# Layer 2 with its last 512 rows as two groups of 256

**Profile.** How to read it: one execution, slowest core, us unless ns; L and a number is a source line. 1 busy time by engine, 2 the same in 40 slices (tenths; PEclk the granted TensorE clock), 3 DMA queues, 4 the chain that set the end, 5 groups by cost and what they waited for, 6 DMA issues and landing times.

```text
span 3306.4 us, 44525 instructions
## 1 busy us (share of the span) xinstructions
PE 3149.7 (95%) x14016; PEld 1877.9 (57%) x14016; DVE 2830.2 (86%) x2872; ACT 2523.5 (76%) x2988; POOL 791.0 (24%) x604
## 2 busy tenths in 40 slices
PE   4999999999999999999999999999999999999975
PEld 4655565556555655656555555555555555565422
DVE  7988888888888888850289999999999999999987
ACT  5899999999999999974566666666666666666643
POOL 5400000000000000000034443344444444344445
PEclk7999999999999999999999999999999999999978
DMA  7566666666666666646555555555555555555300
GB/s 225 162 203 201 193 203 193 195 191 204 192 194 192 205 194 201 199 147 204 167 168 168 159 172 167 163 161 167 173 160 168 159 171 173 160 154 171 96 7 10
DMA packets 310914, 561.18 MB, mean 170 GB/s; under 512 B 12105, under 2 KB 46418, under 8 KB 310738
## 3 DMA queue, kind: packets, MB, share of 16 engines
q1 hardware_dynamic: 310738, 559.07, 57.1%
HBM read 550.64 MB, written 8.39 MB: 169 GB/s over the span
## 4 chain that ended last, share of the span: by engine, by line
PE 40%; issue 22%; ACT 18%; DVE 12%; POOL 6%; SPq 1%; DMA 1%; DVEq 1%; ACTq 0%; POOLq 0%
PE ps_layer L469 13%; PE ps_layer L1129 10%; ACT edge L274 7%; ACT edge L268 7%; PE ps_layer L457 6%; PE ps_layer L1115 6%; POOL y L770 5%; DVE hs L1064 4%; DVE hc L1074 2%; ACT edge L260 2%; DVE conv L991 1%; DVE adj_slot L336 1%; PE ps_layer L1172 1%; PE ps_layer L1188 1%; PE ps_layer L1199 1%
## 5 line engine op out<-in xcount | busy, mean ns | idle before, releaser
L934 ACT ACTIVATE whole<-ps_layer 128x512 f32<-128x512 f32 x1024 | 555.4, 593 | 603.0 <-PE ps_layer L1115 602.5
L469 PE MATMUL ps_layer<-edge,msg 128*128 128x512 f32 x2048 | 938.1, 602 | 34.7 <-DVE yt L348 33.3
L1129 PE MATMUL ps_layer<-whole,h 128*128 128x512 f32 x2048 | 968.6, 595 | 0.0
L770 POOL TENSOR_TENSOR y<-y,hc 128x1024 f32<-128x1024 f32 x224 | 529.4, 2363 | 861.0 <-DVE hc L1074 860.6
L342 DVE SCALAR_TENSOR_TENSOR edge<-edge 128x2048 f32<-128x2048 f32 x256 | 599.9, 2343 | 155.4 <-ACT edge L274 155.2
L1064 DVE TENSOR_TENSOR_SCAN hs<-da,state,ps_layer 128x512 f32<-128x512 f32 x512 | 625.6, 1263 | 3.5 <-ACT da L918 3.5
L469 PEld LDWEIGHTS ps_layer<-edge,msg 128*128 128x128 f32 x2048 | 375.7, 193 | 419.2 <-issue 417.6
L336 DVE SCALAR_TENSOR_TENSOR adj_slot<-adj_slot 128x2048 f32<-128x2048 f32 x256 | 590.5, 2307 | 17.4 <-DMA adj_slot<-in_adj_dram 16.3
L1115 PEld LDWEIGHTS ps_layer<-ident,adj_slot 128*128 128x128 f32 x4096 | 479.7, 141 | 209.7 <-issue 182.8
L457 PEld LDWEIGHTS ps_layer<-ident,adj_slot 128*128 128x128 f32 x4096 | 465.3, 142 | 179.4 <-issue 87.3
L268 ACT ACTIVATE edge<-ps_layer 128x1024 f32<-128x1024 f32 x512 | 515.1, 1099 | 38.7 <-PE ps_layer L457 37.9
(11 more groups left out here) (106 smaller groups left out, 1712.3 us busy)
## 6 DMA issues: line engine op xcount, KB each, us to landing
adj_slot<-in_adj_dram SPq DMA_DIRECT2D x512, 1024.0 KB, 5.3
x_both<-in_x_dram SPq DMA_DIRECT2D x16, 256.0 KB, 6.2
out_dram<-x_both SPq DMA_DIRECT2D x16, 256.0 KB, 6.1
og<-out_dram SPq DMA_DIRECT2D x16, 256.0 KB, 6.1
out_dram<-og SPq DMA_DIRECT2D x16, 256.0 KB, 6.0
b_bc<-in_L_gnn_B_dram SPq DMA_DIRECT2D x1, 512.0 KB, 15.6
w_in_sb<-in_L_gnn_w_in_dram SPq DMA_DIRECT2D x1, 256.0 KB
w_out_sb<-in_L_gnn_w_out_dram SPq DMA_DIRECT2D x1, 128.0 KB
```

The costliest lines, as they stand in the source:

```text
L469: ins = nc.tensor.matmul(acc, msg[:, j, :], edge[:, k % EDGES, b * GR:(b + 1) * GR], start=(j == 0), stop=(j == N // P - 1))
L770: nc.gpsimd.tensor_tensor(v, v, hc[:, k % 2], ALU.add).then_inc(y_added, 1)
L934: nc.scalar.activation(whole[:, k % 2, b, :], bank(b % 2), ACT.Identity).then_inc(kept, 1)
L1129: ins = nc.tensor.matmul(acc, h2[:, j, :], whole[:, k % 2, b, :], start=first, stop=last)
```

**Old kernel.**

| what | value |
|---|---|
| time, median of 3 runs | 3311.54 us (3301.76 to 3317.57) |
| the profiled execution | 3308.16 us, span 3306.4 us |
| PE (TensorE) busy | 3149.7 us, 95% of the span |
| DVE (VectorE) busy | 2830.2 us, 86% |
| ACT (ScalarE) busy | 2523.5 us, 76% |
| POOL (GpSimd) busy | 791.0 us, 24% |
| mean granted TensorE clock | 0.977 |

**Reference program.**

```python
# layer 1: x = x + weights(adj) @ (relu(layernorm(x)) @ W + B)
# layer 2, with h = relu(layernorm(x)):
h = relu(adj @ h @ gcn_w + gcn_b)
h = (h - mean) * rsqrt(var + EPS) * ln_g + ln_b
xc, z = split(h @ w_in)                      # 256 channels each
u  = silu(causal_conv_4_taps(xc))
dt, B, C = parts of u @ w_xp                 # dt = softplus(... @ w_dt + b_dt)
# scan along all 8192 rows, 16 states per channel:
#   state = exp(dt*A) * state + dt*B*u ;  y = state @ C
y = (y + u * D_skip) * silu(z)
out = x + y @ w_out
```

**Patch.** The number of row blocks in a group becomes a function of the group. Groups 0 to 14 keep 512 rows, and groups 15 and 16 have 256 each. All bounds of the stages and all counts that name the last group use `G2 = 17` instead of `G = 16`, so the tail begins at iteration 17 and the last iteration is 19; the hardware loop stays as it is. Tiles keep their size; instructions of the short groups work on the first 256 columns, or on two blocks of 128 rows.

```diff
+G2 = G + 1
...
+    def width(g):
+        return GR // 2 if isinstance(g, int) and g >= G - 1 else GR
+
+    def blocks(g):
+        return width(g) // P
+
+    def rows_of(v, all_groups, g):
+        if isinstance(g, int) and g >= G - 1:
+            first = GR * (G - 1) + (g - G + 1) * width(g)
+            return v[first:first + width(g)].rearrange("(r p) c -> p r c", p=P)
+        return all_groups[g]
...
-        for g in range(G - 1, G + 3):
+        for g in range(G - 1, G2 + 3):
             body(g, g % 2)
...
-        return not isinstance(g, int) or g < G
+        return not isinstance(g, int) or g < G2
...
-        return isinstance(g, int) and g >= G
+        return isinstance(g, int) and g >= G2
...
-            for r in range(RB):
+            for r in range(blocks(g)):
                 ins = nc.tensor.transpose(bank(b % 2)[:, r * P:(r + 1) * P],
...
-            ins = nc.tensor.matmul(acc, h2[:, j, :], whole[:, k % 2, b, :], start=first, stop=last)
+            ins = nc.tensor.matmul(acc[:, 0:w], h2[:, j, :], whole[:, k % 2, b, 0:w], start=first, stop=last)
...
             for h in range(H):
-                nc.vector.tensor_tensor(dbu(k)[h], dtu[:, par, h, :], b_ps[b], ALU.mult).then_inc(dbu_ready, 1)
+                nc.vector.tensor_tensor(dbu(k)[h][:, 0:w], dtu[:, par, h, 0:w], b_ps[b][:, 0:w], ALU.mult).then_inc(dbu_ready, 1)
...
-                nc.vector.tensor_tensor_scan(hs[:, b, h, :], da[:, b, h, :], dbu(k)[h],
+                nc.vector.tensor_tensor_scan(hs[:, b, h, 0:w], da[:, b, h, 0:w], dbu(k)[h][:, 0:w],
                                              state[:, k, h:h + 1], ALU.mult, ALU.add).then_inc(scanned, 1)
...
```

More of the change, by code:

```diff
@@ L754, in body @@
                     after(sp, og_kept, 16 * (g - 2))
-                    sp.dma_start(og[:, :, :], out_v[g - 2]).then_inc(x1g_here, 16)
+                    sp.dma_start(og[:, 0:blocks(g - 2), :], rows_of(out, out_v, g - 2)).then_inc(x1g_here, 16)
         walk(body, sp)
-        sp.wait_ge(og_kept, 16 * G)
+        sp.wait_ge(og_kept, 16 * G2)
     def gpsimd(pool):
@@ L763, in add_item @@
             m = K * (g - 2) + k
-            v = y[:, par]
+            w = width(g - 2)
+            v = y[:, par, :, 0:w]
             pool.wait_ge(hc_ready, m + 1)
@@ L776, in tail_item @@
             pool.wait_ge(scanned, H * (m + 1))
-            pool.wait_ge(c_kept, m + 1 - K * (G - 2))
-            pool.wait_ge(mm_done, K * G)
+            w = width(g - 2)
+            pool.wait_ge(c_kept, m + 1 - K * (G2 - 2))
+            pool.wait_ge(mm_done, K * G2)
             pool.wait_ge(y_added, m - 1)
-            nc.gpsimd.tensor_tensor(tail_hc[:, k % 2], hs[:, k % 2],
-                                    tail_c[:, k % 2:k % 2 + 1, :].to_broadcast([P, H, GR]),
+            nc.gpsimd.tensor_tensor(tail_hc[:, k % 2, :, 0:w], hs[:, k % 2, :, 0:w],
+                                    tail_c[:, k % 2:k % 2 + 1, 0:w].to_broadcast([P, H, w]),
                                     ALU.mult).then_inc(hc_ready, 1)
-            nc.gpsimd.tensor_copy(state[:, k, :], hs[:, k % 2, :, GR - 1]).then_inc(state_kept, 1)
+            nc.gpsimd.tensor_copy(state[:, k, :], hs[:, k % 2, :, w - 1]).then_inc(state_kept, 1)
         def body(g, par):
@@ L797, in body @@
                     after(pool, dt_ready, g - 1)
-                    last = xc[:, :, GR:GR + HIST]
+                    last = xc[:, :, width(g - 2):width(g - 2) + HIST]
                     nc.gpsimd.tensor_tensor(xc[:, :, 0:HIST], last, ones3, ALU.mult).then_inc(hist_ready, 1)
@@ L806, in body @@
                 if k == 0 and final_in(g) and not tail(g - 1):
-                    v = y[:, 1 - par]
+                    v = y[:, 1 - par, :, 0:width(g - 3)]
                     pool.wait_ge(y_added, K * (g - 2))
                     pool.wait_ge(sz_ready, g - 2)
-                    nc.gpsimd.tensor_tensor(v, v, sz[:, 1 - par], ALU.mult).then_inc(y_gated, 1)
+                    nc.gpsimd.tensor_tensor(v, v, sz[:, 1 - par, :, 0:width(g - 3)], ALU.mult).then_inc(y_gated, 1)
                 if k == 12 and prep_in(g):
@@ L815, in body @@
                     after(pool, out_ps, g - 2)
+                    w = width(g - 1)
                     for h in range(H):
-                        nc.gpsimd.tensor_tensor(y[:, 1 - par, h, :], u[:, h, :],
-                                                d_sb[:, h:h + 1].to_broadcast([P, GR]), ALU.mult
+                        nc.gpsimd.tensor_tensor(y[:, 1 - par, h, 0:w], u[:, h, 0:w],
+                                                d_sb[:, h:h + 1].to_broadcast([P, w]), ALU.mult
                                                 ).then_inc(y_start, 1)
@@ L834, in invert @@
             act.wait_ge(a_own, A_OWN * (g - 1) + n + step)
+            v = sig[:, :, 0:width(g - 1)]
             if step == 0:
-                nc.scalar.activation(sig[:, :, :], sig[:, :, :], ACT.Ln, bias=1.0).then_inc(a_own, 1)
+                nc.scalar.activation(v, v, ACT.Ln, bias=1.0).then_inc(a_own, 1)
             else:
-                nc.scalar.activation(sig[:, :, :], sig[:, :, :], ACT.Exp, scale=-1.0).then_inc(ready, 1)
+                nc.scalar.activation(v, v, ACT.Exp, scale=-1.0).then_inc(ready, 1)
         def prep_first(g, par, k):
+            w = width(g - 1)
             if k == 1:
@@ L865, in prep_last @@
                 after(act, xz_ps, 4 * (g - 1))
-                nc.scalar.activation(ht[:, :], misc, ACT.Identity, scale=ln_g_sb[:, 0:1], bias=ln_b_sb[:, 0:1]
+                nc.scalar.activation(ht[:, 0:w], misc[:, 0:w], ACT.Identity, scale=ln_g_sb[:, 0:1], bias=ln_b_sb[:, 0:1]
                                      ).then_inc(ht_ready, 1)
@@ L875, in prep_last @@
                     after(act, dt_ready, g - 1)
-                dst = xc[:, q, HIST:] if q < H else zr[:, q - H, :]
-                nc.scalar.activation(dst, misc, ACT.Identity).then_inc(xz_ready, 1)
+                dst = xc[:, q, HIST:HIST + w] if q < H else zr[:, q - H, 0:w]
+                nc.scalar.activation(dst, misc[:, 0:w], ACT.Identity).then_inc(xz_ready, 1)
             if k in (7, 8):
@@ L882, in prep_last @@
                 after(act, dt_ready, g - 1)
-                exp_minus(sig[:, h, :], conv[:, h, :])
+                exp_minus(sig[:, h, 0:w], conv[:, h, 0:w])
             if k == 8:
@@ L888, in prep_last @@
                 act.wait_ge(xz_ready, 4 * g)
-                exp_minus(sig[:, :, :], zr[:, :, :])
+                exp_minus(sig[:, :, 0:w], zr[:, :, 0:w])
             if k == 11:
@@ L916, in rates @@
                 act.wait_ge(dt_ready, g - 1)
+            w = width(g - 2)
             for h in range(H):
-                nc.scalar.activation(da[:, k % 2, h, :], dt[:, par, h, :], ACT.Exp,
+                nc.scalar.activation(da[:, k % 2, h, 0:w], dt[:, par, h, 0:w], ACT.Exp,
                                      scale=a_sb[:, h, k:k + 1]).then_inc(da_ready, 1)
@@ L933, in body @@
                         act.wait_ge(turned, JB * (K * g + k) + b + 1)
-                        nc.scalar.activation(whole[:, k % 2, b, :], bank(b % 2), ACT.Identity).then_inc(kept, 1)
+                        nc.scalar.activation(whole[:, k % 2, b, 0:width(g)], bank(b % 2)[:, 0:width(g)], ACT.Identity
+                                             ).then_inc(kept, 1)
                     if b == 1 and prep_in(g):
@@ L943, in body @@
                         act.wait_ge(c_here, m + 1)
-                        act.wait_ge(mm_done, K * G)
+                        act.wait_ge(mm_done, K * G2)
                         act.wait_ge(hc_ready, m - 1)
-                        nc.scalar.activation(tail_c[:, k % 2, :], c_ps[k % 2], ACT.Identity).then_inc(c_kept, 1)
+                        w = width(g - 2)
+                        nc.scalar.activation(tail_c[:, k % 2, 0:w], c_ps[k % 2][:, 0:w], ACT.Identity).then_inc(c_kept, 1)
                 if isinstance(g, int) and (g, k) == (0, 1):
@@ L961, in prep @@
             o = OWN * (g - 1)
+            w = width(g - 1)
             if (k, last) == (3, False):
                 dve.wait_ge(gcn_relu, g)
-                for r in range(RB):
+                for r in range(blocks(g - 1)):
                     ins = nc.vector.bn_stats(stats[:, r, :], hn[:, r, :])
@@ L1009, in prep @@
                 after(dve, y_gated, g - 2)
-                nc.vector.tensor_tensor(sz[:, 1 - par], zr[:, :, :], sig[:, :, :], ALU.mult).then_inc(sz_ready, 1)
+                nc.vector.tensor_tensor(sz[:, 1 - par, :, 0:w], zr[:, :, 0:w], sig[:, :, 0:w], ALU.mult).then_inc(sz_ready, 1)
             if (k, last) == (11, False):
-                full, parts = misc[0:3 * BC, :], bcs[:, 1 - par, :]
+                full, parts = misc[0:3 * BC, 0:w], bcs[:, 1 - par, 0:w]
                 dve.wait_ge(xp_ps, g)
                 after(dve, c_here, K * (g - 2))
-                nc.vector.tensor_copy(dtr[3 * BC:3 * BC + RANK, :], misc[3 * BC:3 * BC + RANK, :]
```

(66 more changed lines are left out.)

44 lines of the change are left out of this document (22 added, 22 removed).

**Forecast.** TensorE was taken to bound iterations with a full product, VectorE the drain; 100 + 92 + 66 + 36 + 9 = 303 us against 294 gave about 9 us slower, 3321 us, 8 in 10 between 3298 and 3342.

**After the run.** The edit cost 0.53% of the run time.

The changed kernel takes 3328.97 us (3325.57 to 3334.04, 6 runs) against 3313.47 us (3301.76 to 3317.86, 6 runs): the ratio is 1.0053, with a 95% interval of 1.0036 to 1.0071. By the medians it is slower by 15.5 us, by the interval by 12 to 24 us. The profiled executions differ by 21.2 us in their spans (3327.6 and 3306.4 us); that of the kernel before took 3308.16 us, 5 us less than its median, so the loss in the profiles is a few us larger than that of the medians.

What follows compares the result with a forecast made beforehand.

Steps and rivals of the forecast that it cites:

- the shorter drain is paid for by one more iteration: End of the kernel: one more iteration at VectorE's pace outweighs the shorter drain, about 9 us slower.
- Product halved, so TensorE stops binding: Last two product iterations: PE stops binding, VectorE shrinks less; the first takes 100 us by VectorE's busy time.
- Iteration 16, predicted at 92 us: Second iteration with half a product: 16 items of group 14 make 82 us, half a preparation with waits 10.
- VectorE takes over 19.5 us of multiplies: Group 14's states, no longer in the tail: VectorE multiplies by C instead of GpSimd, 16 x 1.22 us.
- The two half drains: After the product: half group with states and preparation 66 us, half-width states of the last 36, end 9.
- window of 120 us: Kernel before, after the product: one group's preparation and states together, PE busy 78 of 120 us.
- its last stretch: Kernel before, from the start of the last product iteration: 106 + 120 + 59 + 9 = 294 us.
- the 106 us of the window: Kernel before, one iteration with layer 2's product: TensorE sets the pace, PE busy 105.25 us, VectorE 100.62.
- The sum for the changed kernel, 303 us: Changed kernel, same last stretch: 100 + 92 + 66 + 36 + 9 = 303 us against 294.
- The strongest way to faster: Last stretch: preparation waits scale with width, iterations run at VectorE's bare work, 272 us, giving 3290 us; faster by over 0.5%: 0.13.

**Why the prediction was right: the added iteration is not paid for.**

The prediction said 3321 us, 9 us slower, within half a per cent of before, with a range of 3298 to 3342 us. The median was 3328.97 us, slower by 15.5 us, inside the range. Whether the loss stays within half a per cent isn't decided: the ratio is 1.0053, with an interval of 1.0036 to 1.0071. The direction was right, and so was the reason in the main: the shorter drain is paid for by one more iteration. VectorE's pace was shown for iteration 16, which now has half a product and half a preparation; the half-wide iteration 17 behind it was held more by hand-overs between the engines.

**The main cause.** The split adds an iteration of 58.05 us, half a preparation and half the states, and nothing gives back as much. Counted from one preparation's last VectorE instruction to the next, iteration 15 gains 0.5 us, iteration 16 gains 2.0, and the drain of the last group, now half as wide, gains 34.8 (80.8 to 46.0 us, with the boundary in front of it). That leaves a loss of 20.7 us in the profiled executions. Iterations 15 and 16 give so little because VectorE's own work is as long as they are, and a half-wide item takes it 1.94 us where a whole one takes 3.54. From iteration 15 to the end VectorE's busy time rose from 251.4 to 275.1 us while its waits went from 30.7 to 27.7.

**Product halved, so TensorE stops binding: true, and worth nothing.** The prediction said that TensorE sets the pace with a full product and that iteration 15 would then take 100 us instead of 106. Both engines set it. With half the product iteration 15 took 103.51 instead of 104.04 us; with VectorE's multiply by C nearly left out and the full product, 104.06; with both cut, 87.06, and the kernel 3295.51.

**Iteration 16, predicted at 92 us, was 95.28**, at VectorE's pace as said: with the multiply by C nearly left out in it alone, it fell to 80.59 us and the kernel to 3312.84 us.

**VectorE takes over 19.5 us of multiplies: true by the rows, but not the loss.** The prediction charged them to iteration 16 and did not look at what they replace. With the old 16 groups and only group 14's multiplies by C moved to VectorE, the kernel took 3309.0 us, not slower than the 3313.2 beside it: iteration 16 grew by 6.1 us and the boundary behind it, where VectorE had waited for the sum in PSUM, became 7.0 us shorter. So the loss belongs to the split. In the changed kernel, moving the half group's multiplies of iteration 17 to VectorE as well left the time at 3330.06 us.

**The two half drains, predicted at 66, 36 and 9 us, were 63.3, 32.85 and 7.87.** That hand-overs would not halve was right: with 6.8 us of VectorE's work taken out of the added iteration it became only 2.2 us shorter. That 66 came so near is partly luck. It is half of a window of 120 us that was too long, and 6 us for hand-overs; iteration 16 of the kernel before with its boundary is 106.8 us, and 63.3 is 9.9 us more than half of that.

**The term that was mis-sized is the one of the kernel before.** The prediction summed its last stretch to 294 us; cut on VectorE it is 282.2. The window of 120 us began at 3118 us, but both engines were still at iteration 15: TensorE's last multiplies of the product began at 3127.48, and VectorE ended the iteration at 3128.29. So 10 us were counted twice, and the 106 us of the window taken for an iteration were 104.04 for this one. The sum for the changed kernel, 303 us, was right to the measured 302.9, with errors of up to 3.5 us in its terms that cancel. So the profile's loss was 20.7 us where 9 were forecast; with 282 in place of 294 the same sum would have said about 3332 us. The strongest way to faster, VectorE at its bare work for 272 us, was out of reach, since VectorE's busy time alone was 275.1.

**What is open.** How the loss divides between extra work and waits depends on the path: against the run with 16 groups and group 14's multiplies on VectorE, the changed kernel had 14.7 us more of work and 6.6 us more of waits; with the half group's multiplies on VectorE too, it had 21.3 us more of work (about 11 of them these multiplies) and 1.1 us less of waits, at the same time. Of the work, two half items in place of a whole one make 5.4 us over a group; the rest wasn't divided up. TensorE's clock was never varied by itself: over iteration 17 its mean granted clock was 0.71, and 0.50 at the start, where VectorE's longest wait in it, 3.20 us, was, so part of that iteration may be the clock's. And iteration 16 of the kernel before took 97.32 us in one execution and 93.60 in another, so the sizes by iteration are good to a few us only. A split into other widths wasn't tried.

**What to carry to other kernels.**

Before splitting the last group of a pipeline, ask whether the engine that works through the drain is idle in the iterations that get shorter; here it was not. Cut the trace at the same instruction of that engine, not where another engine ends, and add its busy time over the whole stretch: here 251 of 282 us, which left 31 us to win and 24 us of new work to pay. Relieving an engine that is busy for 99% of an iteration can still be worth nothing, if a second one needs the same length, as here in iteration 15.

**What the runs showed of the hardware.**

In the tail path, where GpSimd multiplies the states by C, some of VectorE's instructions with two inputs in SBUF got longer when GpSimd was at work. In iteration 16 of the kernel before, a product of 128x4 elements took 2362 ns; it takes 161 ns in an iteration with a product. GpSimd's multiply had begun 0.01 us ahead of it, and both ended at about the same time. GpSimd's timeline, then VectorE's:

```profile
3150.68 2.35 POOL L781 TENSOR_TENSOR whole<-hs,whole 128x1024 f32<-128x1024 f32 x1 [6.41 <-DVE hs L1064]
```

```profile
3150.69 2.36 DVE L97 TENSOR_TENSOR work<-work,var 128x4 f32<-128x4 f32 x1
3153.09 0.17 DVE L98 TENSOR_SCALAR work<-work 128x4 f32<-128x4 f32 x1
```

The convolution steps of iteration 16 had a mean of 1406 ns against 751 in an iteration with a product. In the kernel with 16 groups in which VectorE multiplies group 14's states by C too, the mean was 752 ns in both iterations 15 and 16:

```profile
L991 DVE SCALAR_TENSOR_TENSOR conv<-xc,conv_w_sb,conv 128x512 f32<-128x512 f32 x6 | 8.4, 1406 | 0.2
```

```profile
L992 DVE SCALAR_TENSOR_TENSOR conv<-xc,conv_w_sb,conv 128x512 f32<-128x512 f32 x12 | 9.0, 752 | 0.4
```

There GpSimd only adds, and it starts when VectorE turns to instructions that read PSUM (GpSimd at 3149.95 us, VectorE at 3150.01). That is most of why 19.5 us of multiplies raised VectorE's busy time by only 9.0 us from iteration 15 to the end: the convolution steps took 3.9 us less, the 128x4 product 2.2 and one more product (`xc`) 2.0. The rest is two instructions of 1.22 us that closed group 14's sum in PSUM and aren't there. The Trainium skill, "SBUF — State Buffer", section "SBUF: two separate sides", calls the pair of ports that the two engines share an exclusive lock: whoever starts first has it for the whole instruction. The trace agrees, with 2.36 us for the 128x4 product behind a GpSimd instruction of 2.35 us.
